# Four more masks of transposed scores written into PSUM by VectorE instead of TensorE, in a masked attention and mixture-of-experts kernel

## What was changed

Tiles 8, 9, 12 and 15 join the list of tiles whose mask VectorE copies into the bank; the copies stand in VectorE's program right behind the maxima of score tiles 19, 21, 23 and 27 (behind the split of the maxima and the normalisation where these follow the same maximum). TensorE leaves out the four mask matmuls and waits for the copies. Nothing else differs.

```diff
-        SEEDED = (22, 23, 24)
-        SEED_AFTER_MAXIMUM = {}
+        SEEDED = (8, 9, 12, 15, 22, 23, 24)
+        SEED_AFTER_MAXIMUM = {19: 8, 21: 9, 23: 12, 27: 15}
```

## What the kernel has to compute

```python
def gnn(h_target, h_neigh, adjacency, edge_types, Wq, bq, Wk, bk, Wv, bv, Wo, bo, E):
    msg = h_neigh[None, :, :] + E[edge_types]
    q = (h_target @ Wq.T + bq).reshape(Bt, H, DH)
    k = (msg @ Wk.T + bk).reshape(Bt, Bn, H, DH)
    v = (msg @ Wv.T + bv).reshape(Bt, Bn, H, DH)
    scores = jnp.einsum('bhd,bnhd->bhn', q, k) / np.sqrt(DH)
    mask = adjacency[:, None, :] == 0
    scores = jnp.where(mask, -1e9, scores)
    attn = jax.nn.softmax(scores, axis=-1)
    attn = jnp.where(mask, 0.0, attn)
    return jnp.einsum('bhn,bnhd->bhd', attn, v).reshape(Bt, d) @ Wo.T + bo

# ffn: layernorm, router, top 2 of 8 experts, W1 (128x512), gelu, W2 (512x128)
x = x + gnn(layernorm(x), h_neigh, adj, adj, ...)
x = x + ffn(layernorm(x), ...)
```

## Where the time went without the edit

| | |
|---|---|
| time, median of 3 runs | 113.52 us (112.6 to 116.39) |
| the profiled execution, its own time | 112.3 us |
| its span in the trace | 110.5 us |
| PE busy | 103.4 us (94%) |
| DVE (VectorE) busy | 79.7 us (72%) |
| ACT (ScalarE) busy | 72.3 us (65%) |
| L494 mask matmuls | 29, 11.3 us busy |
| granted TensorE clock | 1.00 |

### One profiled run, no edit

How to read it: one execution, slowest core, us unless ns; L and a number is a source line. 1 busy time by engine, 2 the same in 40 slices (tenths; PEclk the granted TensorE clock), 3 DMA queues, 4 the chain that set the end, 5 groups by cost and what they waited for, 6 DMA issues and landing times.

```text
span 110.5 us, 2391 instructions
## 1 busy us (share of the span) xinstructions
PE 103.4 (94%) x821; PEld 85.2 (77%) x821; DVE 79.7 (72%) x279; ACT 72.3 (65%) x153; POOL 31.3 (28%) x43
## 2 busy tenths in 40 slices
PE   5867999979999999999999999999999999999991
PEld 2424756647666667657689999999999999999990
DVE  5888699789377795766996738979998566673331
ACT  1346999739899497687887665655656565656530
POOL 5346890097849440050203233202000000000000
DMA  1887897230660150320000000000000100000001
GB/s 38 238 278 168 190 312 287 79 113 6 193 190 3 42 156 1 118 75 0 6 0 0 3 6 0 0 0 0 6 0 8 42 0 6 0 0 0 0 6 47
DMA packets 9065, 7.23 MB, mean 65 GB/s; under 512 B 1038, under 2 KB 7358, under 8 KB 9054
## 3 DMA queue, kind: packets, MB, share of 16 engines
q1 hardware_dynamic: 7982, 6.48, 18.6%
q0 software_dynamic: 128, 0.14, 2.1%
q10 hardware_dynamic: 944, 0.46, 1.4%
HBM read 6.72 MB, written 0.26 MB: 63 GB/s over the span
## 4 chain that ended last, share of the span: by engine, by line
PE 77%; DMA 8%; ACT 6%; SPq 4%; DVE 2%; issue 1%
PE bank L585 24%; PE bank L497 7%; PE bank L570 7%; PE bank L494 7%; PE bank L571 7%; PE bank L572 7%; PE bank L513 6%; DMA KA<-minus_ones 5%; PE bank L454 5%; DMA QA<-nmaxT 2%; PE bank L704 2%; ACT KA L733 2%; PE bank L433 1%; ACT QA L733 1%; DVE junk L900 1%; ACT L812 1%
## 5 line engine op out<-in xcount | busy, mean ns | idle before, releaser
L812 ACT ACTIVATE PT<-bank,cols 128x256 f32<-128x256 f32 x64 | 30.1, 475 | 18.9 <-PE bank L572 18.9
L585 PE MATMUL bank<-w_sb,PT 128*128 128x128 f32 x240 | 36.4, 274 | 0.0
L585 PEld LDWEIGHTS bank<-w_sb,PT 128*128 128x128 f32 x240 | 31.8, 190 | 0.0
L900 DVE CUSTOM_DVE_ANT_0 junk<-bank,maskb 128x512 bf16<-128x512 f32 x32 | 21.7, 690 | 6.0 <-PE bank L454 5.8
L570 PE MATMUL bank<-xe_part,w_part 128*128 128x256 f32 x64 | 23.2, 363 | 0.1
L763 ACT ACTIVATE PT<-bank 128x512 f32<-128x512 f32 x32 | 18.0, 596 | 4.3 <-PE bank L497 3.7
L571 PE MATMUL bank<-xe_part,w_part 128*128 128x256 f32 x64 | 18.1, 282 | 0.0
L572 PE MATMUL bank<-xe_part,w_part 128*128 128x256 f32 x64 | 18.0, 281 | 0.0
L497 PE MATMUL bank<-QA,KA 66*128 66x256 f32 x64 | 17.7, 371 | 0.0
L1043 DVE SCALAR_TENSOR_TENSOR acc<-bank,wexp,acc 128x128 f32<-128x128 f32 x30 | 9.2, 346 | 10.4 <-PE bank L585 9.5
L454 PE MATMUL bank<-KA,QA 66*128 66x512 f32 x32 | 13.5, 432 | 1.7 <-DVE mx L900 0.9
(11 more groups left out here) (138 smaller groups left out, 136.4 us busy)
## 6 DMA issues: line engine op xcount, KB each, us to landing
w_sb<-in_L_ffn_W_dram SPq DMA_DIRECT2D x16, 256.0 KB, 5.4
adj_sb<-in_adj_dram SPq DMA_DIRECT2D x2, 512.0 KB, 5.7
adj_sb<-in_L_ffn_b_dram SPq DMA_DIRECT2D x1, 512.0 KB, 4.6
hn_sb<-in_L_gnn_h_neigh_dram ACTq DMA_DIRECT2D x1, 256.0 KB, 3.9
x_sb<-in_x_dram SPq DMA_DIRECT2D x1, 128.0 KB, 3.1
x_sb<-in_x_dram ACTq DMA_DIRECT2D x1, 128.0 KB, 3.8
out_dram<-acc SPq DMA_DIRECT2D x1, 128.0 KB, 2.3
out_dram<-acc SPq DMA_DIRECT2D x2, 64.0 KB, 1.5
```

Of the source, the lines that this page charges most:

```text
L585: last = pe.matmul(bank[S_BANK[m % 2]][:, t * P:(t + 1) * P], hid[:, n % NH_RING, t * P:(t + 1) * P], w2_sb[:, e, c, :], start=(m == 0 and ...
L812: act.activation(hid[:, n % NH_RING, :], bank[X_BANK[(NU * NX_U + n) % len(X_BANK)]][:, 0:TOK], ACT.Gelu, bias=cols[:, C_B1 + n % HALF_E:C ...
L900: dve.tensor_tensor_reduce(out=junk[:, n % 2, :], in0=bank[S_BANK[n % 2]][:], in1=maskb[:, unit[u][0] * HT + t, :], scale=1.0, scalar=-3e3 ...
```

## Forecast, written ahead of the run

The prediction took TensorE to bound the kernel from 28 to 44 us: -0.93 us of matmul and about +1.35 us of new waiting give +0.4 us on 113.52, so 113.9 us, range 112.4 to 115.3.

## On the chip

The edit cost 0.6% of the run time.

The kernel after takes 113.50 us (median of 20 runs, 112.68 to 114.70) against 112.89 us before (20 runs): a ratio of 1.006, 95% interval 1.0032 to 1.0088. That is 0.6 us more, between 0.36 and 0.99 us: within 2%, and clear of noise.

What follows compares the result with a forecast made beforehand.

Steps and rivals of the forecast that it cites:

- TensorE bounds the kernel here, so a mask is worth 0.23 us on the path.: From 28 to 44 us TensorE is always busy; each mask matmul removed saves about 0.23 us, four 0.93 us at most.
- The copy for tile 8 is free.: It fits VectorE's idle 1.78 us after the maximum starting at 27.52 us; TensorE gains 0.23 us.
- The copy for tile 9 is where the gain is lost, plus 0.1 us.: It ends near 32.15 us, after the maximum of 30.71; the gain so far is lost, plus about 0.1 us.
- The copy for tile 12 gains 0.23 us for TensorE, while the maxima behind it, up to maximum 27, run 0.35 us late.: It ends near 34.9 us, TensorE needs it at 35.5: 0.23 us gained; the maxima behind it run 0.35 us late.
- The copy for tile 15 starts behind the late maximum 27 and the normalisation and makes TensorE about 0.4 us late.: It runs from near 38.6 to 39.35 us; the scores began at 38.92, so TensorE ends about 0.4 us late.
- This reaches the end almost unchanged.: From 42 us on TensorE stays full, so the net +0.4 us carries to the end, giving about 113.9 us.

## Review

### Why the prediction was right in its outcome and not in its steps

The forecast was 113.9 us, 0.4 us more than before, and no change beyond 2%. The measurement gave 113.5 us, 0.6 us more (0.36 to 0.99). The direction and the frame held: the masks taken from TensorE give less than the waits for copies take. That the size came near is in part luck. The forecast put the 0.4 us into TensorE's waits, which cost 0.19 us, and had nothing for a part outside the core's span, which grew by 0.39 us; one error fills the gap of the other. The 113.9 us also stood on a time before of 113.52 us, the median of three runs, which over 20 runs is 112.89 us.

The slowdown has two parts. Their sum of 0.58 us answers to the measured 0.61 us (113.50 - 112.89):

- 0.19 us inside the attention, from the mask matmul of tile 7 to that of tile 18: TensorE took 12.11 us before and 12.30 us after. The cause is shown: VectorE's copies make TensorE wait for longer than the four masks took, and the loss that is left at the end is that of the copy for tile 15, which stands behind a normalisation in VectorE's program (0.18 us).
- 0.39 us outside the span of the core's instructions. The measured time less the span is 1.79 us for the kernel before (1.74 to 1.85 in the 50 runs that stand beside the experiments; the 20 runs behind the 112.89 us were measured without spans) and has a median of 2.18 us after; 14 of 19 runs lie between 2.07 and 2.22 us, the other five between 2.87 and 3.08 us. This part is only located. Its cause is open.

Point by point:

1. "TensorE bounds the kernel here, so a mask is worth 0.23 us on the path." The price was right, the reach was not. With the four masks left out and nothing in their place, the stretch fell by only 0.44 us of about 0.9. ScalarE, busy for 3.95 of 4.00 us from 32 to 36 us before the change, was just behind. With one rounding of 0.62 us moved out of its queue, the same omission gave 0.79 us. That row stood on the page for the forecast and I read only TensorE's number from it.

2. "The copy for tile 8 is free." It was, and TensorE was 0.21 us ahead behind it: the two query matmuls that follow tile 8 started 1.39 us behind the mask of tile 7 after (31.42 - 30.03) and 1.60 us before (31.41 - 29.81). The next copy took the gain back.

3. "The copy for tile 9 is where the gain is lost, plus 0.1 us." So it was: TensorE waited 0.33 us, the longest wait that the trace named, and the mask of tile 10 stood 0.13 us late behind it (34.02 - 30.03 = 3.99 us against 33.67 - 29.81 = 3.86). But it was not the cause of the loss. With tile 9 given back to TensorE the stretch was 12.31 us, as with it. The named wait ran beside a longer path, and removing it changed nothing.

4. "The copy for tile 12 gains 0.23 us for TensorE, while the maxima behind it, up to maximum 27, run 0.35 us late." The copy was in time for TensorE and maximum 24 behind it started 0.35 us late, as said. Then this step failed, in two ways. The gain did not stay: score 26 needs maximum 24, and the forecast had no term for that. TensorE was 0.10 us ahead when score 26 started (35.88 - 30.03 = 5.85 us against 35.76 - 29.81 = 5.95), and the next mask matmul was 0.01 us late (6.19 us against 6.18). And the lateness did not stay either: maximum 26 had waited 0.21 us for TensorE before and did not now, and maximum 27 and the normalisation started 0.01 us late, not 0.35. The copy itself waits for exponential 9, and ScalarE ends that 4.4 us behind the mask of tile 7, before and after, however early TensorE is. So with copies for tiles 8 and 12 alone TensorE saved 0.44 us on two masks and lost 0.46 us, waiting for the copy ahead of the scores of tile 12 (0.17 us) and for maximum 24 ahead of score 26 (0.24 us): stretch 12.13 us against 12.11.

5. "The copy for tile 15 starts behind the late maximum 27 and the normalisation and makes TensorE about 0.4 us late." The place was right and the size was not. TensorE waited 0.17 us for it, and the kernel with copies for tiles 8, 12 and 15 took 12.31 - 12.13 = 0.18 us longer in the stretch than the one with 8 and 12. As maximum 27 was not late, the next instruction behind the copy started at 39.14 - 30.03 = 9.11 us behind the mask of tile 7, where the forecast had the copy end at 39.35 - 29.81 = 9.54 us. TensorE's wait for it was 0.17 us in all three kernels with this copy, also in the one where a moved rounding let the copy for tile 12 start 0.4 us earlier. So by the traces the cost comes from standing behind the normalisation, and not from the copy for tile 12; a copy placed elsewhere was not tried.

6. "This reaches the end almost unchanged." It did inside the span (the last matmuls of the two traces, at 106.19 and 106.65 us, stand 0.46 us apart, of which 0.22 us were there before tile 7). But the measured time is not the span, and the forecast had no term for what lies outside. It grew in every kernel that gave VectorE more instructions: to 2.03 us with the copies made into SBUF, to 2.05 us with four writes of one column, to 2.17 us with two such writes, to 2.47 us with the copies for tiles 8 and 12, to 2.45 us without the one for tile 9 (six runs, 1.86 to 2.67 us), to 2.15 us with the four copies and a rounding moved. It stayed at 1.79 and 1.78 us in the two kernels that only left matmuls out. So a few added instructions, with the waits ahead of them, are enough for 0.26 to 0.38 us without any work of weight. They are not all of it: the two copies into PSUM, whose kernel also leaves out two mask matmuls, came to 2.47 us where two small writes at the same places came to 2.17 us. And in the two kernels with small writes the time itself did not measurably rise (112.73 and 112.77 us, ratios 0.9985 and 0.9997), as their spans were 0.3 and 0.2 us shorter; only with the copies did both rise (with those for tiles 8 and 12 the ratio was 1.0090). I did not try whether instructions on another engine do the same, nor whether the waits or the writes are what counts.

The Trainium skill, in "Runtime: NRT & Kernel Launch", section "The ~15µs preamble/postamble breakdown", speaks of a gap between a profile's total and the reported time that is the same for all kernels. That is another pair of quantities. For the pair here, the measured time and the span of the core's instructions, the gap is not the same: 1.79 us in one kernel and 2.47 us in another that differs by two copies and two matmuls. The section "Instruction fetch mechanics" of the same page says that each engine's program is fetched in blocks; no run here shows whether that has to do with it.

The copies into SBUF were a lighter control than they were meant to be. The copy of a mask took 0.685 us into PSUM and 0.43 us into SBUF, from the same source and in the same shape. The Trainium skill, "VectorE: DVE Perf Modes", section "Why PSUM operands drop a tier", says that a PSUM operand keeps VectorE from its faster modes; the two rows agree with that.

### What to carry to other kernels

When an instruction is taken from the engine that bounds a stretch, look in the same row for the engine that comes second: one at 3.95 of 4.00 us can take part of the gain back, here 0.35 of about 0.9 us. A helper's work that needs a result of a third engine (a copy into a bank that an exponential must leave first) starts at that engine's pace. What stands behind it in the helper's queue is late until the queue reaches idle time: here 0.35 us at the next maximum and 0.01 us two maxima later. The bounding engine pays for the first of these if it waits for it. And the wait that the trace names as the longest is only a candidate: the test is to take it away, and here that brought nothing.

### What was not expected of the hardware

The time outside the core's span was not a constant. It was 1.74 to 1.85 us in 50 runs of the kernel before, and its median rose to 2.05 us with four one-column writes added on VectorE and to 2.47 us with two copies in place of two matmuls. A difference of 0.3 to 0.7 us between two kernels of this length can lie wholly there, so the span and the time are to be compared separately before a cause is looked for in the trace.
